# The attention residual is added by a product with the identity, and ScalarE copies the sum out of the bank

**Profile.** The page is one execution under the profiler, slowest core; times in us unless marked ns, Lnnn a source line. Parts: engine busy times, 40 slices in busy tenths (PEclk is TensorE's granted clock), DMA queues, the critical chain, the costliest instruction groups (busy, mean ns, idle before and its releaser), DMA issues. The chain is left out here.

```text
span 174.1 us, 4524 instructions
## 1 busy us (share of the span) xinstructions
PE 154.8 (89%) x1683; PEld 112.5 (65%) x1683; DVE 118.9 (68%) x214; ACT 83.2 (48%) x213; POOL 97.7 (56%) x192
## 2 busy tenths in 40 slices
PE   7688888899889897889899999898999999999980
PEld 2244555466566565556566666587888888888860
DVE  5738667588975687967897766497754368864363
ACT  2220366466556435556474575934332635322560
POOL 7650699977884556796652587239686170200062
PEclk9999999999999999999999999999999999999997
DMA  5945225071254343252502003742900000100002
GB/s 164 302 161 188 66 62 183 23 250 41 66 145 134 79 158 73 74 167 86 193 16 68 17 23 98 260 177 88 399 4 0 0 0 0 48 18 0 0 0 62
DMA packets 15614, 16.95 MB, mean 97 GB/s; under 512 B 1564, under 2 KB 14172, under 8 KB 15324
## 3 DMA queue, kind: packets, MB, share of 16 engines
q1 hardware_dynamic: 12872, 13.71, 24.1%
q10 hardware_dynamic: 2720, 2.95, 5.7%
HBM read 8.53 MB, written 0.56 MB: 52 GB/s over the span
## 5 line engine op out<-in xcount | busy, mean ns | idle before, releaser
L720 ACT ACTIVATE probs<-t_ps 128x1024 f32<-128x1024 f32 x32 | 32.8, 1024 | 31.5 <-PE t_ps L989 31.4
L1208 DVE TENSOR_REDUCE negmax<-s_ps 128x8 f32<-128x1024 f32 x30 | 36.6, 1219 | 11.9 <-PE s_ps L958 11.1
L958 PEld LDWEIGHTS s_ps<-terms 31*128 31x128 f32 x240 | 15.6, 185 | 10.6 <-issue 6.3
L989 PE MATMUL t_ps<-terms 32*128 32x128 f32 x256 | 21.1, 283 | 0.9 <-ACT probs L720 0.9
L958 PE MATMUL s_ps<-terms 31*128 31x128 f32 x240 | 19.8, 283 | 1.9 <-DVE negmax L1208 1.7
L1006 PE MATMUL o_ps<-probs,v_flat 128*32 128x128 f32 x512 | 20.6, 279 | 0.0
L989 PEld LDWEIGHTS t_ps<-terms 32*128 32x128 f32 x256 | 16.7, 185 | 3.0 <-issue 1.6
L541 POOL TENSOR_TENSOR on<-o_sb,rl 128x256 f32<-128x256 f32 x16 | 11.8, 739 | 11.7 <-DVE rl L1216 11.5
L1216 DVE RECIPROCAL rl<-l_sb 128x128 f32<-128x128 f32 x16 | 15.1, 945 | 3.0 <-DMA l_sb<-o_sb 3.0
L1294 DVE TENSOR_TENSOR g_buf<-sil,s_ps 128x512 f32<-128x512 f32 x12 | 8.2, 682 | 11.3 <-ACT sil L765 11.3
L1294 DVE TENSOR_TENSOR g_buf<-sil,t_ps 128x512 f32<-128x512 f32 x12 | 8.2, 686 | 10.3 <-ACT sil L765 10.3
(11 more groups left out here) (197 smaller groups left out, 367.6 us busy)
## 6 DMA issues: line engine op xcount, KB each, us to landing
terms<-parts SPq DMA_DIRECT2D x22, 256.0 KB, 2.6
probs<-gates_dram SPq DMA_DIRECT2D x2, 1024.0 KB, 5.6
gate_rows<-gates_dram SPq DMA_DIRECT2D x2, 768.0 KB, 5.1
l_sb<-o_sb SPq DMA_DIRECT2D x32, 32.0 KB, 1.8
gate_w<-in_gate ACTq DMA_DIRECT2D x6, 128.0 KB, 2.2
up_w<-in_up ACTq DMA_DIRECT2D x6, 128.0 KB, 3.0
down_w<-in_down ACTq DMA_DIRECT2D x3, 256.0 KB, 2.7
gate_rows<-gates_dram SPq DMA_DIRECT2D x1, 512.0 KB, 4.5
```

Of the source, the lines that this page charges most:

```text
L720: act.activation(probs[:, i % 2, P * h:P * (h + 8)], t_ps[:, :], ACT.Exp, scale=SCALE)\
L958: mm = pe.matmul(s_out[:, at_c:at_c + P], of[:, 0, c], of[:, 1, c], start=not causal, stop=True, skip_group_check=causal)
L989: mm = pe.matmul(t_ps[:, at_c:at_c + P], of[:, 1, c], of[:, 0, c], start=not causal, stop=True, skip_group_check=causal)
L1208: dve.tensor_reduce(negmax[:, i % 2, 8 * half:8 * (half + 1)], max_bank(u)[:, :].rearrange("p (h k) -> p h k", h=8), AX_X, ALU.max, negate ...
```

**Timings so far.**

- median of 3 runs: 179.78 us (177.77 to 184.57)
- the profiled execution: 175.83 us, span 174.1 us, granted TensorE clock 0.994
- TensorE, weight loads: 154.8 us (89%), 112.5 us (65%)
- VectorE: 118.9 us (68%)
- ScalarE: 83.2 us (48%)
- GpSimd: 97.7 us (56%)
- residual additions of VectorE: 8, 291 to 292 ns each, first at 38.4 us, last at 75.0 us

**Task.**

```python
x = x + xattn(layernorm(x), ctx)        # softmax attention, then @ Wo.T + bo
x = x + ffn(layernorm(x), ...)          # dense path and expert path, both read layernorm(x)
```

**Patch.** The residual is now the first product of the accumulation in `m_ps`: identity times `x_sb`, issued ahead of the wait for the normalised attention output, for cross items only. VectorE no longer adds, and takes the statistics straight from the bank. ScalarE waits for the first statistics instruction and then copies the bank to `x2`; that copy releases the bank for the next item and `x2` for GpSimd's `apply2`, which now waits for it. On ScalarE the copy stands in the slot between the first and the second half of the exponentials.

```diff
--- before.py
+++ after.py
@@ -545,6 +545,7 @@
 
             def apply2(b):
                 pool.wait_ge(ln2_rstd, b + 1)
+                pool.wait_ge(wo_read, b + 1)
                 pool.tensor_scalar(xn2[:, b, :], x2[:, b, :], mv[:, 1, b, 0:1], rstd[:, 1, b:b + 1],
                                    ALU.subtract, ALU.mult).then_inc(ln2_ready, 1)
 
@@ -732,6 +733,11 @@
                     act.wait_ge(on_done, i - 1)
                 act.copy(o_sb[:, i % 2, :], o_ps[:, 0:2 * P]).then_inc(o_out, 1)
 
+            def take_x2(b):
+
+                act.wait_ge(st2, 2 * b + 1)
+                act.copy(x2[:, b, :], m_ps[:, 0:P]).then_inc(wo_read, 1)
+
             def attn_out(i):
                 b = i - B
                 act.wait_ge(wo_ready, i + 1)
@@ -827,6 +833,7 @@
                 if n in LOADS_DOWN:
                     load_down(*LOADS_DOWN[n])
                 at(take_gateT, GATE_T.get(n - 1))
+                at(take_x2, cross_at(n - 5))
                 at(attn_out, self_at(n - 5))
                 evac_round(n, 1)
                 at(exps, item_at(n - 2), 1)
@@ -1008,14 +1015,20 @@
                 mm.then_inc(pv_done, 1)
 
             def project_o(i):
-                pe.wait_ge(on_done, i + 1)
                 if i:
                     pe.wait_ge(wo_read, i)
                 else:
                     pe.wait_ge(bo_set, 1)
+
+                residual = i < B
+                if residual:
+                    pe.wait_ge(xbo_ready, i + 1)
+                    pe.matmul(m_ps[:, 0:P], ident[:, :], x_sb[:, i, :], start=True, stop=False)
+                pe.wait_ge(on_done, i + 1)
                 w = wo if i < B else fwo
                 for u in range(2):
-                    mm = pe.matmul(m_ps[:, 0:P], on[:, i % 2, cols(u)], w[:, u, :], start=(u == 0), stop=(u == 1))
+                    mm = pe.matmul(m_ps[:, 0:P], on[:, i % 2, cols(u)], w[:, u, :],
+                                   start=(u == 0 and not residual), stop=(u == 1))
                 mm.then_inc(wo_ready, 1)
 
             def up(J):
@@ -1215,14 +1228,9 @@
                     dve.wait_ge(on_done, i - 1)
                 dve.reciprocal(rl[:, i % 2, :], l_sb[:, i % 2, :]).then_inc(rec_done, 1)
 
-            def residual(b):
+            def ln2_stats_of(b):
                 dve.wait_ge(wo_ready, b + 1)
-                dve.wait_ge(xbo_ready, b + 1)
-                dve.tensor_tensor(x2[:, b, :], m_ps[:, 0:P], x_sb[:, b, :], ALU.add).then_inc(wo_read, 1)
-
-            def ln2_stats_of(b):
-                dve.wait_ge(wo_read, b + 1)
-                dve.bn_stats(stats[:, 1, b, :], x2[:, b, :]).then_inc(st2, 1)
+                dve.bn_stats(stats[:, 1, b, :], m_ps[:, 0:P]).then_inc(st2, 1)
                 dve.wait_ge(st2, 2 * b + 1)
                 dve.bn_aggr(mv[:, 1, b, :], stats[:, 1, b, :]).then_inc(st2, 1)
                 dve.wait_ge(st2, 2 * b + 2)
@@ -1379,7 +1387,6 @@
             split_q(1)
             for n in range(SLOTS):
                 at(maxima, item_at(n), 0)
-                at(residual, cross_at(n - 5))
                 at(ln2_stats_of, cross_at(n - 5))
                 at(attn_scale, self_at(n - 6))
                 at(attn_norm, self_at(n - 7))
```

**After the run.** Slower: a run takes 2.6% more time than it did.

The changed kernel took 181.11 us (median of 4 executions, 179.4 to 182.08) against 178.78 us for the kernel before (4 executions, 175.77 to 184.57), measured beside it on the same chip; ratio 1.0257, 95% interval 1.0188 to 1.0326: slower, though it is not settled whether by more than 2%. A ratio leaves out executions over 1.5% above the fastest of their own kernel, so it is not the quotient of the two medians, which is 1.013. Repeated later with more executions the same change gave 1.0088 (1.0006 to 1.0169), and the unchanged kernel timed against itself gave 0.9883 (0.9783 to 0.9983), so chance moves a ratio by more than its interval says. The size is known only roughly, some 1% to 2.5%. What varies is TensorE's granted clock: executions of either kernel can have stretches at half clock. The traces say more than the medians, because in them a microsecond can be followed.

A forecast was written before the change was run, and what follows sets the result against it. No engine was taken as full in the eight cross-attention slots, which TensorE products awaited by VectorE and ScalarE tie together. Terms -1.1 + 0.1 + 0.4 = -0.6 us took 179.78 us to 179.2 us, range 175.8 to 181.8 us.

The forecast's parts named there:

- VectorE's saving: Cross-item slots: VectorE loses the residual addition, 0.32 us, eight times, 2.6 us in all, little of it on the path.
- the sign of the sum: Whole kernel: -1.1 + 0.1 + 0.4 = -0.6 us, so slightly faster, called no change that matters.
- the term of -1.1 us: Two later slots and GpSimd's chain behind the statistics give back about 0.3 us in three or four slots.
- the row with the reduction at 60.09 us: VectorE, slot of 59.15: reduction starts when TensorE has the next scores ready, whatever VectorE did before.
- so mostly hidden; I count 0.1 us: TensorE: identity product of 0.26 us fills idle time before the normalisation wait; 0.1 us lost in slots with less idle.
- 0.4 us of loss: Empty slot: exponential behind ScalarE's copy starts 1.3 us late, ending at 55.87; next scores had started at 55.94.
- Seven copies of ScalarE: ScalarE: copy of about 0.27 us ends before the second exponential, so it is free in seven slots.
- The stated way to a slower kernel: ScalarE waits for VectorE's statistics: exponentials 0.3 us late eight times, 1.3 us in empty slot; 183.5 us; slower by over 2%: 0.20.

**Why the prediction was wrong.**

**The main cause.** The kernel became slower (181.11 us against 178.78, ratio 1.0257, interval 1.0188 to 1.0326) because the product with the identity adds TensorE instructions, four for each item, 24 up to the place in question. This moves a 16 KB packet of TensorE's own instructions onto the moment when the softmax sums of item 6 (the seventh of the 16 blocks of 128 queries that the attention works through) travel between partitions. The sums land in 2.88 us instead of 1.82, TensorE stands idle 1.72 us instead of 0.80 ahead of the next projection (1.2 to 1.3 us lost), and behind that idle time its granted clock fell from 1.00 to 0.50 for 6.8 us (another 1.7 to 1.8 us). Three variants show it. The kernel before with 30 TensorE instructions more, no more columns and no part of the change had a landing of 2.96 us, an idle time of 1.95 us and the same fall of the clock in its trace. The whole change with 102 further instructions, which put the packet elsewhere, had a landing of 1.83 us, no fall of the clock behind it and a ratio of 1.0017 (0.9967 to 1.0066). The change without the product had 1.83 us, no fall there and 1.0025 (0.9952 to 1.0098). What is not shown is the exact size: part of the measured 2.6% is chance in the clock.

**VectorE's saving, 2.6 us in all, lies mostly off the path, and 1.1 us of it come back.** The first half was right: VectorE lost 0.32 us a slot. The second failed, and with it the sign of the sum: the term of -1.1 us measured 0. Before the empty slot the repeated run of the change is 0.37 us late, not early. Nothing was gained either where nothing disturbed item 6: the change with the packet moved away was 1.17 us late at the first half of item 8 and 1.28 from item 10 on, of which 1.03 are from another late transfer, so 0.25 us are the change's own. Of the row with the reduction at 60.09 us the prediction said that it starts when TensorE has the scores ready; the row shows no idle time ahead of it, so VectorE's own chain ended last there, but barely: with the addition gone the reduction waits 0.23 us for TensorE.

**TensorE's product is issued ahead of the wait for the normalisation, "so mostly hidden; I count 0.1 us".** Right in kind for the time that the engine spends. It costs 0.15 us in each of two slots, 0.30 us, of which little is left by item 8, and nothing where TensorE waited anyway (the weight loads waited 0.15 us instead of 0.79). This is the step that failed most: the sum priced the product by its busy time alone, and its 24 instructions cost 1.2 to 1.3 us of waiting and 1.7 to 1.8 us of clock through the packet that they moved.

**In the empty slot (the step of the pipeline between cross- and self-attention that takes no new item) the exponential starts 1.3 us late behind the copy, and 0.4 us of loss stay.** The first half was right, 1.36 us measured in the repeated run (from 53.56 us in the kernel before to 55.29 us, of which 0.37 were lost already). The loss was smaller: by the first half of item 8 that run was 0.15 us behind in all.

**Seven copies of ScalarE are free.** Right. With the copy but without the product the kernel took 177.59 us, ratio 1.0025 (0.9952 to 1.0098), and its trace lost 0.2 us beside a chance fall of the clock.

**The stated way to a slower kernel** was that ScalarE waits for the statistics in each slot and gives 183.5 us. The kernel did become slower, and 181.11 us even lies in the range of 175.8 to 181.8 us, but by a way that the prediction does not name, so that is luck: the copies ended ahead of the exponentials that follow them in every slot but the empty one (61.66 against 62.08 in the slot behind it).

**The clock.** No sentence of the prediction asked what TensorE's idle times would do to its clock, though the granted clock of 0.994 beside a spread of 177.77 to 184.57 us hinted that other executions had stretches at half clock. Part of the measured 2.6% is such chance: the profiled execution lost 1.70 us to a fall at 18.7 us, before the change acts. The fall behind item 6 is not of that kind. It came in the three traces with 1.72 to 1.95 us of idle time there and in none of the four with 0.68 to 0.83 us; nor did it come in the two where four filler products shortened the idle time to 0.87 and 0.94 us, though the sums landed as late. An idle time of 1.06 us in the kernel before had no fall behind it either:

```profile
83.41 0.41 PE L933 MATMUL s_ps<-causal_bf,ident_bf 128*64 128x256 bf16 x4 [1.06 <-DVE negmax L1208]
```

The page "TensorE: Matmul & The Clock Gate" of the Trainium skill, section "What's actually happening", says that the default state is throttled and that activity is what releases the throttle; the trace agrees in that the clock fell behind an idle time, the longest of the attention stages at 1.72 us, and came back at 80.1 us while TensorE was at work.

**What to carry to other kernels.**

A change that adds instructions to a busy engine also moves that engine's instruction transfers, one every 260 instructions or so here, against all other DMA traffic; when a small transfer on the path suddenly takes a microsecond longer, look for one beside it before blaming the work that the change added. A cheap test is the same kernel with its filler products cut into smaller ones: more instructions, no other work. And an idle time of TensorE can cost twice, once as itself and once through the clock behind it (behind 1.72 to 1.95 us the clock fell in three traces of three, behind the 1.06 us of the kernel before it did not), so a "hidden" product is judged by the longest idle time that it leaves.

**What the runs showed that was not expected.**

An instruction packet of 16 KB, mostly 0.9 to 1.4 us long, delays a 32 KB transfer of 512-byte rows by 0.7 to 1.9 us when it starts between 0.18 us ahead of the issue and 1.22 us behind it (23 transfers of 23); from 1.6 us behind the issue on it does nothing. In the five traces with a late item 6 one sixteenth of the rows waits until the packet has ended, so the transfer and the packet share one of the 16 DMA engines; that is read from the times, as the trace does not name the engine. The packet starts at nearly the same place in the work for 20 to 44 added instructions, which stays open. Why the clock fell at 18 us in two of nine traces and at 53 to 55 us in three, with the same idle times of TensorE shortly ahead of it in most of the others, stays open too.
